# A graph kernel: distance products of the count over 60 partitions, node totals at the ninth turn of the sort, and two subtractions of stage 2 in one operation each

### What is the reference?

```python
def _L0(h, ..., src, dst, etype):
    x, y, c = h[src], h[dst], w_comp[etype]
    msg = einsum('eb,ebo->eo', c, einsum('ei,bio->ebo', x, weight))
    x_hat = x @ A1_w.T + A1_b
    y_hat = y @ A2_w.T + A2_b + rel_emb[etype]
    a = tanh(relu(sum(x_hat * y_hat, -1) / sqrt(32)))
    nei = segment_sum(a[:, None] * msg, dst)
    last_e = segment_max(arange(E), dst)
    curr = h[src[last_e]] @ self_loop_weight
    return relu(where(in_deg > 0, nei + curr, 0))

def _L1(u, weights, edge_index):
    row, col = edge_index
    return segment_sum(weights[:, None] * (u[col] - u[row]), row)

x = _layernorm(x + _L0(x, ..., src, dst, etype))
x = _layernorm(x + _L1(x, edge_weight, [src, dst]))
```

### Which lines change?

Counting: the coefficients `row_c` get one copy for each half, zero in the other half's partitions, so the two distance products of a step run over all 60 partitions instead of 28 each. The totals and the places of the nodes come one turn earlier (`PLACE` 8, all 52 counting steps ahead of the ninth turn), `place_nodes` moves into that turn, a semaphore of its own lets POOL start on `start_u`, and 16 instead of 10 chunk rows are fetched ahead of stage 1. Stage 2: the rest is one subtraction of 136 columns instead of four of 34, the third term one of 136 instead of two of 68.

```diff
-        row_c = early([UP + KP, GC, P], BF16)
+        row_c = early([UP + KP, 2, GC, P], BF16)
...
-        PLACE = 9
-        EARLY_ROWS = 2 * SQ
+        PLACE = 8
+        EARLY_ROWS = 3 * SQ + 1
...
-            po.wait_ge(place_ready, 1)
+            po.wait_ge(start_ready, 1)
             for s in range(SLOTS):
...
+            po.wait_ge(place_ready, 1)
             for b in range(2):
                 po.wait_ge(sums_stored[b], 16 * (GROUPS // 2))
...
-                    te.matmul(dist[i % 2][:, h * W:(h + 1) * W], feat_m[h * UP:h * UP + KP, i, :],
-                              row_c[h * UP:h * UP + KP, :, :].rearrange("k m j -> k (m j)"), start=True, stop=True)
+                    te.matmul(dist[i % 2][:, h * W:(h + 1) * W], feat_m[:, i, :],
+                              row_c[:, h, :, :].rearrange("k m j -> k (m j)"), start=True, stop=True)
...
-            shares = [24, 1, 5, 1, 5, 2, 5, 3, 5]
+            shares = [25, 1, 5, 1, 6, 2, 5, 2]
             shares += [HH - sum(shares)]
...
+            v.memset(row_c[:, :, :, :], 0.0)
...
-            v.tensor_tensor(row_c[:, :, :], line_w[:, :].unsqueeze(1).to_broadcast([UP + KP, GC, P]),
-                            m_mask[:, :].unsqueeze(2).to_broadcast([UP + KP, GC, P]), ALU.mult)
+            for h in range(2):
+                kp = slice(h * UP, h * UP + KP)
+                v.tensor_tensor(row_c[kp, h, :, :], line_w[kp, :].unsqueeze(1).to_broadcast([KP, GC, P]),
+                                m_mask[kp, :].unsqueeze(2).to_broadcast([KP, GC, P]), ALU.mult)
...
-                v.tensor_copy(start_u[:, :], first_f[:, :])
+                v.tensor_copy(start_u[:, :], first_f[:, :]).then_inc(start_ready, 1)
...
+                if n == PLACE:
+                    place_nodes()
                 for j in reversed(range(k - CUT)):
...
-                if n + 1 == PLACE:
-                    place_nodes()
...
-                    for j in range(GC):
-                        m = v.tensor_tensor(wx_rest[b][:, j, :], wx[b][:, j, :], wx_terms[b][:, j, 0, :], ALU.subtract)
-                    m.then_inc(rest_ready1, 1)
+                    v.tensor_tensor(wx_rest[b][:, :, :], wx[b][:, :, :], wx_terms[b][:, :, 0, :], ALU.subtract
+                                    ).then_inc(rest_ready1, 1)
...
-                    for two in (slice(0, 2), slice(2, GC)):
-                        m = v.tensor_tensor(wx_terms[b][:, two, 2, :], wx_rest[b][:, two, :], wx_terms[b][:, two, 1, :],
-                                            ALU.subtract)
-                    m.then_inc(wx_terms_ready1, 1)
+                    v.tensor_tensor(wx_terms[b][:, :, 2, :], wx_rest[b][:, :, :], wx_terms[b][:, :, 1, :], ALU.subtract
+                                    ).then_inc(wx_terms_ready1, 1)
```

More of the change, by code:

```diff
@@ L350, in graph_kernel @@
         place_ready = sem("place_ready")
+        start_ready = sem("start_ready")
         filled = sem("filled")
```

### What does the profiler show before the change?

How to read it: one execution, slowest core, us unless ns; L and a number is a source line. 1 busy time by engine, 2 the same in 40 slices (tenths; PEclk the granted TensorE clock), 3 DMA queues, 4 the chain that set the end, 5 groups by cost and what they waited for, 6 DMA issues and landing times.

```text
span 1343.0 us, 34529 instructions
## 1 busy us (share of the span) xinstructions
PE 1124.3 (84%) x11254; PEld 673.8 (50%) x11254; DVE 1069.9 (80%) x3037; ACT 849.1 (63%) x1446; POOL 911.3 (68%) x962
## 2 busy tenths in 40 slices
PE   4996179999999999999999039998999989998995
PEld 1443034455555555555544026666666666666664
DVE  8988735798888788878875558888888878888886
ACT  6863034465666566656652038887888878887884
POOL 3003776777777777777777767777777777777772
PEclk9998565799999999999985569999999999999998
DMA  6601365755666565556652111111111111111110
GB/s 204 149 0 30 69 117 123 156 110 109 111 110 111 110 111 110 111 107 112 110 106 45 22 18 14 14 14 13 14 14 14 13 13 14 14 14 13 14 14 17
DMA packets 215981, 86.83 MB, mean 65 GB/s; under 512 B 189532, under 2 KB 205031, under 8 KB 215876
## 3 DMA queue, kind: packets, MB, share of 16 engines
q0 software_dynamic: 36912, 45.90, 20.4%
q1 hardware_dynamic: 178626, 39.55, 14.4%
q10 hardware_dynamic: 398, 0.83, 0.2%
HBM read 67.07 MB, written 19.13 MB: 64 GB/s over the span
## 4 chain that ended last, share of the span: by engine, by line
POOL 36%; PE 23%; DVE 19%; issue 16%; DMA 3%; DVEq 1%; ACT 1%; SPq 1%; POOLq 0%; ACTq 0%
POOL gx L702 30%; DVE z L1291 5%; PE ps L835 4%; DVE arena L1213 3%; PE ps L821 3%; PE ps L827 3%; PE ps L843 3%; DVE arena L1214 3%; POOL gx L675 2%; PE ps L849 2%; DVE yT L1296 2%; POOL arena L693 2%; PE ps L859 2%; PE ps L854 2%; DVE valT L1312 1%
## 5 line engine op out<-in xcount | busy, mean ns | idle before, releaser
L915 PE MATMUL ps<-arena 128*128 128x272 bf16 (+2 forms) x3744 | 492.2, 285 | 99.7 <-ACT arena L1044 79.6
L702 POOL DMA_INDIRECT gx<-x_tab,idx_dst x416 | 404.0, 971 | 138.2 <-issue 131.9
L675 POOL DMA_INDIRECT gx<-src_tab,sidx x416 | 395.2, 950 | 133.6 <-issue 123.1
L915 PEld LDWEIGHTS ps<-arena 128*128 128x128 bf16 x3744 | 345.0, 98 | 247.4 <-DVE arena L1428 120.6
L1428 DVE TENSOR_TENSOR arena<-arena 128x1020 bf16<-128x1020 bf16 x416 | 284.5, 685 | 21.0 <-DVE arena L1468 20.7
L1291 DVE TENSOR_TENSOR z<-ps,xsT 128x512 f32<-128x512 f32 x416 | 273.6, 679 | 23.5 <-PE ps L821 12.9
L1038 ACT ACTIVATE arena<-iota_k,arena 128x384 bf16<-128x384 f32 x416 | 229.9, 600 | 0.5 <-PE ps L915 0.5
L1044 ACT ACTIVATE arena<-arena,ones 128x1536 bf16<-128x1536 bf16 x104 | 163.8, 1575 | 3.4
L821 PE MATMUL ps<-compT,rep 48*128 48x512 bf16 x416 | 136.8, 412 | 0.2 <-issue 0.2
L835 PE MATMUL ps<-z,base_w 128*32 128x128 f32 x3328 | 124.4, 295 | 0.5 <-ACT sum_rows L996 0.5
L981 ACT ACTIVATE compT<-ps 48x512 bf16<-48x512 f32 x104 | 61.5, 591 | 88.7 <-PE ps L866 88.7
(11 more groups left out here) (246 smaller groups left out, 1316.0 us busy)
## 6 DMA issues: line engine op xcount, KB each, us to landing
types_b<-type_tab SPq DMA_DIRECT2D x104, 86.0 KB
fill_tab<-arena SPq DMA_DIRECT2D x8, 832.0 KB, 8.6
gx<-src_tab,sidx POOLq DMA_INDIRECT x416
fill<-fill_tab SPq DMA_DIRECT2D x104, 64.0 KB
scan_tab<-sum_rows SPq DMA_DIRECT2D x104, 64.0 KB
gx<-x_tab,idx_dst POOLq DMA_INDIRECT x416
keep_all<-keep_tab SPq DMA_DIRECT2D x52, 64.0 KB, 6.7
src_tab<-x_sb SPq DMA_DIRECT2D x4, 400.0 KB
```

The lines of the kernel that those rows point to most:

```text
L675: g.indirect_dma_start(gx[b][:, c % STREAMS, :], None, src_tab, bass.IndirectOffsetOnAxis(sidx[:, c:c + 1], 0)).then_inc(gathered[b], 16)
L702: g.indirect_dma_start(g1[b][:, c % GC, :], None, x1_tab, bass.IndirectOffsetOnAxis(idx_dst[:, c:c + 1], 0)).then_inc(gathered1[b], 16)
L915: m = te.matmul(sums[h], row_hot[b][:, j, h * P:(h + 1) * P], spread[b][:, j, a, 0:cols], start=False, stop=True, skip_group_check=True)
```

### How long did it take before?

| | |
|---|---|
| time, median of 3 | 1354.63 us (1349.37 to 1356.24) |
| the profiled execution's own time | 1344.81 us |
| its span | 1343.0 us |
| PE busy | 1124.3 us (84%) |
| DVE busy | 1069.9 us (80%) |
| POOL busy | 911.3 us (68%) |
| ACT busy | 849.1 us (63%) |
| granted clock of PE, mean | 0.913 of full |
| largest line of the chain that ended last | POOL, the stage 2 gathers (L702), 30% |

### What happened to the run time?

The kernel now needs 0.9% more time.

The changed kernel takes 1367.61 us (median of 5, 1364.62 to 1369.23) against 1354.63 us (1349.37 to 1356.44): a ratio of 1.009, 95% interval 1.0066 to 1.0114. It is slower by 13 us. The profiled execution has a span of 1365.4 us against 1343.0 us.

What follows compares the result with a forecast made beforehand. It took POOL to bound stage 2 by its gathers and the chain ahead of stage 1 to run through POOL without a gap. The terms +4 - 5 - 1 gave -2 us, so 1352.5 us, range 1343 to 1361.

Steps and rivals of the forecast that it cites:

- the wider products stream the same columns, and I count nothing for them: Counting steps on PE: the two distance products over 60 partitions cost no more time than before, so 0 us.
- The scatters 4 us sooner: Ahead of stage 1: with all counting before the ninth turn, POOL's scatters begin near 113 us instead of 116.94.
- The six more chunk rows, 8 us, and so the start rows 4 us later: POOL ahead of stage 1: six more rows at 1.34 us each; start rows and stage 1 come some 4 us later.
- Five us back in stage 1: Stage 1: six rows fewer; nothing saved at PE's 0.50 clock, later about four paid for where POOL sets the pace, 5 us.
- Stage 2, where the single subtractions gain under 1 us: Stage 2: DVE gains some 25 us but waits that much longer for gathered data; only the last turn shows, under 1 us.
- The way to be slower that I named: Stage 1: later start keeps PE at 0.50 clock three turns more, six rows give nothing back, +4 +8, 1367 us; slower: 0.12.

### Why was the prediction wrong?

**The step that failed: "the wider products stream the same columns, and I count nothing for them."** This is the main cause of the measured outcome. The two products of a counting step lay in partitions 0 to 27 and 32 to 59, and the trace shows both under way within 0.02 us of the start: the pair took 0.60 us, as long as one. Over all 60 partitions they share rows, the second starts 0.4 us behind the first, and the pair takes 1.03 us. With the narrow products put back alone, the changed kernel went from 1367.6 to 1350.95 us; with the wide products put alone into the kernel before, it went from 1354.0 to 1366.1 us. And with both products still 28 partitions high but in the same partitions (the counts come out wrong then, the work has the same shape), the pair took 1.03 us too, so what counts is that they share rows and not how many rows each has. The page "TensorEngine Tiling (Array Packing)" of the Trainium skill says, under Key Properties, that different tiles can run weight loads and matmuls in parallel; by that rule the trace agrees, with 0.60 us for a pair and 602 ns for one.

**How 0.32 us became 13 us.** A counting step took 1.44 us before and 1.76 us after, and PE paced it both times. Its matmuls follow one another without a gap, while ACT, at 1357 ns a copy, waited for PE's last product 0.08 us a step before and 0.40 us after. PE had no slack, so the whole delay of the pair shows in the step. Fifty-two steps make 52 x 0.32 = 16.6 us, of which the sort on DVE hid a part. In the changed kernel DVE waited 19.6 us for PE in the sort, with the narrow products put back 6.7 us, which is 12.9 us less; and the sort began 0.9 us sooner (15.25 against 16.14 us), as DVE made the coefficients in one operation of 0.68 us instead of two of 1.37 us together. Together that is 13.8 us, and the start rows, which stand at the end of the chain to stage 1, came 13.7 us sooner. Nothing later took the delay back: ahead of turn 76 of stage 1 it was still 13.7 us, and at the end 15.9 us by the profiled spans.

**The scatters 4 us sooner**, since all counting is done ahead of the ninth turn. Forecast near 113 us. With the narrow products they began at 111.75, 5.2 us sooner than the 116.94 of before: the mechanism was right. In the changed kernel they began at 125.45, because all 52 slow steps stand ahead of the ninth turn.

**The six more chunk rows, 8 us, and so the start rows 4 us later.** With the narrow products the start rows came at 166.36, 3.0 us after the 163.37 of before: right. In the changed kernel it was 16.7 us.

**Five us back in stage 1**, where those six rows are missing. Mis-sized where I looked for it. From the warm-up matmuls ahead of turn 12 to the one ahead of turn 24, where I saw the rows paid for, the kernels with 10 early rows took 60.5 and 60.6 us (the latter from 284.2 to 344.8, with the wide products alone) and those with 16 took 60.0 and 60.1 (the latter from 288.9 to 348.9), so about 0.5 us. Another part came sooner, ahead of the first full turn: from the start rows to the first block of message matmuls there were 26.6 and 26.8 us with 10 rows and 23.9 and 25.5 with 16. That the rows are the cause there was not tried by itself. Without the wide products the sum came out at -3.1 us by the medians (interval -10 to 0 us from the ratio), where -2 was forecast, though not by the terms as given.

**Stage 2, where the single subtractions gain under 1 us.** Right by the trace, though it was not tried alone. The four subtractions went from 0.50 to 0.29 us a turn and the third term from 0.36 to 0.29; from 830 to 1300 us DVE's wait for gathered data rose from 51.2 to 77.5 us, 0.28 us a turn, just what the subtractions and the third term had saved. The gathers took 1.29 us each before and after.

**The way to be slower that I named**, a full clock that comes later in stage 1, gave the right time (1367 us) for the wrong reason. The profiled spans do hold such an effect: the kernel before had a stretch of full clock from 232 to 248 us, and four turns, from one block of message matmuls at 228.4 us to the one at 251.2, took 22.8 us instead of 4 x 7.76 = 31.0, which is 8.2 us less; the changed kernel had no such stretch from 207 us until its warm-up at 289 us. This is likely why the profiled spans lie 22 us apart and the medians only 13. That the clock isn't the cause of the slower median is shown by the changed kernel with narrow products, which has no such stretch either until its warm-up at 274 us: its profiled execution took 1351.49 us at a mean granted clock of 0.911, that of the changed kernel 1367.61 us at 0.911 too.

### What carries over to other kernels?

Before two small matmuls are widened with zero rows, look whether they run at the same time: count how many are under way in a window of 0.05 us, or compare the length of the pair with that of one. Equal column counts do not mean equal time when the partitions were disjoint. And before something is added to an engine, look whether it waits at all. Here another engine seemed to set the pace, since ACT was busy for 1.36 of the 1.44 us of a step; but ACT waited for PE in every step, if only for 0.08 us, while PE's matmuls followed one another without a gap, and so the 0.32 us came on top of each step.

### What did the runs show of the hardware?

- Two matmuls of 28 partitions and 512 columns, at partitions 0 and 32, overlapped entirely: 0.60 us for the pair, as for one. In the same partitions the pair took 1.03 us, the same as two of 60 partitions. Whether it is the rows of the array or the reading of the same partitions that keeps two matmuls apart, these runs don't tell.
- The clock column can print 1.00 where the lengths say otherwise. During the count it stood at 1.00, yet a single product of 512 columns took 602 to 631 ns; in stage 1 one of 512 columns took 0.62 us at 0.50 and 0.40 us at 1.00. Compare the length of a known matmul before a printed level is believed. All prices of the products here are for the lower level.
- From the pair's start to the next matmul, one of 60 partitions, it took 0.83 us behind the 60-partition pair and 0.96 us behind the 28-partition pair in the same rows. So the change from one height to the other seems to cost some 0.13 us; this was not tried by itself. The page "TensorEngine Tiling (Array Packing)" of the Trainium skill says, under Key Properties, that a change of tiling mode drains TensorE; the 0.13 us fit that, but don't prove it.
- The time of one and the same kernel tends to go with its mean granted clock, though not strictly: of the executions of the changed kernel with narrow products, the one of 1339.44 us had a mean clock of 0.925 and the one of 1354.10 us had 0.911, but the one of 1340.75 us had 0.917 and the one of 1345.99 us had 0.922.
